# Causal attention: two sets of scores in two row halves of TensorE, and the values multiplied once a unit

## The diff under test

The number of products of parts falls from nine to six (48 rows). q and key hold their rows twice, at partitions 0 and 64, the second copy with the extra row of the maxima. Every score product is cut into 64 by 64 tiles: the maxima scores use rows 0 to 63 of the array, the reversed scores rows 64 to 127, and each makes its 128 output partitions by two products of 64. The mask products are cut in the same way. The two kinds are issued in turn within a group, after both waits. The values of a whole unit are multiplied in one go, in the next unit after its fourth group; pt holds a whole unit, twice. The transposes of the output come a unit later. The stage before it writes six copies of parts where it wrote nine, in seven DMAs a batch where it used six.

```diff
-KR = 9 * DK
+KR = 6 * DK
+UP = 64
...
-                            src = parts[:, r, m, i, :].unsqueeze(1).to_broadcast([P, 3, L])
-                            sp.dma_start(d["qk9"][m, bass.ds(b, 1), rows].rearrange("a c k h t -> (a k h) c t"), src).then_inc(out[r], 16)
-
-                    sp.wait_ge(out[r], (n + 1) * 96)
+                    for m, i, rows in ((0, 0, slice(0, 4, 3)), (0, 0, slice(5, 6)), (0, 1, slice(1, 5, 3)), (0, 2, slice(2, 3)),
+                                       (1, 0, slice(0, 3)), (1, 1, slice(3, 5)), (1, 2, slice(5, 6))):
+                        dst = d["qk6"][m, bass.ds(b, 1), rows].rearrange("a c k h t -> (a k h) c t")
...
+                    sp.wait_ge(out[r], (n + 1) * 112)
...
 NG = len(GROUPS)
-ENDS = [4, 8, 10, 11]
+ROWS = [0, 512, 896, 1152, 1280]
...
         k = Scope(nc, ctx, "a")
-        q = k.sb("q", [KR + 1, 4, HG, L], BF16)
-        key = k.sb("key", [KR + 1, 4, HG, L], BF16)
+        q = k.sb("q", [UP + KR + 1, 4, HG, L], BF16)
...
+        eye_f, eye = k.sb("eye_f", [P, 2, P]), k.sb("eye", [P, 2, P], BF16)
...
 
                 for m, dst in ((0, q), (1, key)):
-                    sp.dma_start(dst[0:KR, hg, :, :], d["qk9"][m, bass.ds(i, 1), :, :, hg * HG:(hg + 1) * HG].rearrange("a c k h t -> (a c k) h t")).then_inc(ld[hg], 16)
+                    for lo in (0, UP):
+                        src = d["qk6"][m, bass.ds(i, 1), :, :, hg * HG:(hg + 1) * HG].rearrange("a c k h t -> (a c k) h t")
+                        sp.dma_start(dst[lo:lo + KR, hg, :, :], src).then_inc(ld[hg], 16)
 
             def row(n, hg):
 
                 sp.wait_ge(top_ready, n + 1)
...
-            def scores(n, slot, g):
+            def room(n, slot, g):
+
+                if at_least(n * NG + g, 2):
+                    pe.wait_ge(maxed, n * NG + g - 1)
+                    pe.sem_inc(pe_passed, 1)
+
+            def reversed_room(n, slot, g):
+
+                if at_least(n * NG + g, 2):
+                    pe.wait_ge(raised, n * NG + g - 1)
+                    pe.sem_inc(pe_passed, 1)
+
+            def scores(n, slot, g, j, masked):
 
                 qt, h0, hn, w = max_groups(g)
-                bank = (slot * NG + g) % 2
-                if at_least(n * NG + g, 2):
-
-                    pe.wait_ge(maxed, n * NG + g - 1)
-                for j in range(hn):
-                    h, lo = h0 + j, j * w
-                    nc.tensor.matmul(psA[:, bank, lo:lo + w], q[0:KR, slot, h, qt * P:(qt + 1) * P], key[0:KR, slot, h, 0:w], start=True, stop=False)
-                    ins = nc.tensor.matmul(psA[:, bank, lo + w - P:lo + w], eye[:, :], mask[:, 0, :], start=False, stop=True)
-                ins.then_inc(scored, 1)
-
-            def reversed_scores(n, slot, g):
+                bank, lo = (slot * NG + g) % 2, j * w
+                for at in range(0, P, MQ):
+                    if masked:
+                        ins = mask_rows(psA, 0, bank, at, lo + w - P)
+                    else:
+                        ins = nc.tensor.matmul(psA[at:at + MQ, bank, lo:lo + w], q[0:KR, slot, h0 + j, qt * P + at:qt * P + at + MQ],
+                                               key[0:KR, slot, h0 + j, 0:w], start=True, stop=False, skip_group_check=True)
+                return ins
+
+            def reversed_scores(n, slot, g, j, masked):
 
                 kt, h0, hn = GROUPS[g]
                 w = (TQ - kt) * P
-                bank = (slot * NG + g) % 2
-                if at_least(n * NG + g, 2):
-
-                    pe.wait_ge(raised, n * NG + g - 1)
-                for j in range(hn):
-                    h, lo = h0 + j, j * w
-                    nc.tensor.matmul(psB[:, bank, lo:lo + w], key[:, slot, h, kt * P:(kt + 1) * P], q[:, slot, h, kt * P:L], start=True, stop=False)
-                    ins = nc.tensor.matmul(psB[:, bank, lo:lo + P], eye[:, :], mask[:, 1, :], start=False, stop=True)
-                ins.then_inc(rev_scored, 1)
+                bank, lo = (slot * NG + g) % 2, j * w
+                for at in range(0, P, MQ):
+                    if masked:
+                        ins = mask_rows(psB, UP, bank, at, lo)
+                    else:
+                        ins = nc.tensor.matmul(psB[at:at + MQ, bank, lo:lo + w], key[UP:UP + KR + 1, slot, h0 + j, kt * P + at:kt * P + at + MQ],
+                                               q[UP:UP + KR + 1, slot, h0 + j, kt * P:L], start=True, stop=False, skip_group_check=True)
+                return ins
+
+            def mask_rows(ps, row, bank, at, lo):
+
+                for half in range(at // 64, (at + MQ) // 64):
+                    ins = nc.tensor.matmul(ps[at:at + MQ, bank, lo:lo + P], eye[row:row + 64, half if MQ == P else 0, 0:MQ],
+                                           mask[row:row + 64, half, :], start=False, stop=True, skip_group_check=True)
+                return ins
+
+            def both(n, slot, g, ahead):
+
+                if ahead:
+                    room(n + 2, (slot + 2) % 4, g)
+                reversed_room(n, slot, g)
+                for j in range(GROUPS[g][2]):
+                    for masked in range(2):
+                        if ahead:
+                            up = scores(n + 2, (slot + 2) % 4, g, j, masked)
+                        down = reversed_scores(n, slot, g, j, masked)
+                if ahead:
+                    up.then_inc(scored, 1)
+                down.then_inc(rev_scored, 1)
...
-            def sum_v(n, slot, kt):
-                pe.wait_ge(raised, n * NG + ENDS[kt])
-                if kt == 0:
-                    pe.wait_ge(v_ready, n + 1)
-                    if at_least(n, 1):
-
-                        pe.wait_ge(o_copied, n)
-                for h in range(HG):
-                    ins = nc.tensor.matmul(psO[32 * h:32 * h + 32, kt * P:L], vaug[:, slot % 2, kt, h, :], pt[:, kt % 2, h, 0:L - kt * P], start=kt == 0, stop=kt == TQ - 1)
+            def sum_v(n, slot):
+
+                pe.wait_ge(raised, (n + 1) * NG)
+                pe.wait_ge(v_ready, n + 1)
+                if at_least(n, 1):
+
+                    pe.wait_ge(o_copied, n)
+                for kt in range(TQ):
+                    for h in range(HG):
+                        ins = nc.tensor.matmul(psO[32 * h:32 * h + 32, kt * P:L], vaug[:, slot % 2, kt, h, :],
+                                               pt[:, slot % 2, h, ROWS[kt]:ROWS[kt + 1]], start=kt == 0, stop=kt == TQ - 1, skip_group_check=True)
                 ins.then_inc(summed, 1)
...
-                            pe.wait_ge(ld[(hg + 2) % 4], (i + 1 + (hg >= 2)) * 32)
+                            pe.wait_ge(ld[(hg + 2) % 4], (i + 1 + (hg >= 2)) * 64)
...
-                    if ahead:
-                        scores(n + 2, (hg + 2) % 4, g)
-                    reversed_scores(n, hg, g)
-                    if g == 2 and not (first and hg == 0) and not (last and hg == 3):
-                        turn_top(n + 1, (hg + 1) % 2)
-                    if g == 4 and not (first and hg == 0):
-                        turn_o(n - 1, (hg + 1) % 2)
-                    if g == 5:
-                        sum_v(n, hg, 0)
-                    if g == 9:
-                        sum_v(n, hg, 1)
-                sum_v(n, hg, 2)
-                sum_v(n, hg, 3)
+                    both(n, hg, g, ahead)
+                    if g == 3:
+                        if not (first and hg == 0) and not (last and hg == 3):
+                            turn_top(n + 1, (hg + 1) % 2)
+                        if not (first and hg == 0):
+                            sum_v(n - 1, (hg + 3) % 4)
+                        if not (first and hg < 2):
+                            turn_o(n - 2, hg % 2)
+
+            def finish():
+                sum_v(UN - 1, 3)
+                for n in (UN - 2, UN - 1):
+                    turn_o(n, n % 2)
...
-                    if g == 5 and not (first and hg == 0):
-                        divide(i if hg else i - 1, n - 1, (hg + 3) % 4)
+                    if g == 6 and not (first and hg < 2):
+                        divide(i if hg >= 2 else i - 1, n - 2, (hg + 2) % 4)
...
-                    if g in (0, 4, 8, 10) and not (first and hg == 0 and kt < 2):
-
-                        act.wait_ge(summed, n * TQ + kt - 1)
-                    nc.scalar.activation(pt[:, kt % 2, h0:h0 + hn, 0:w], psB[:, (hg * NG + g) % 2, 0:hn * w].rearrange("p (h w) -> p h w", w=w),
+                    if g == 0 and not (first and hg < 2):
+
+                        act.wait_ge(summed, n - 1)
+                    nc.scalar.activation(pt[:, hg % 2, h0:h0 + hn, ROWS[kt]:ROWS[kt + 1]], psB[:, (hg * NG + g) % 2, 0:hn * w].rearrange("p (h w) -> p h w", w=w),
                                          ACT.Exp, scale=INV_SQRT_DK).then_inc(raised, 1)
-                    if g == 1 and not (first and hg == 0):
+                    if g == 5 and not (first and hg == 0):
...
-    dram("qk9", (2, B, 9, DK, NH, L), BF16)
+    dram("qk6", (2, B, 6, DK, NH, L), BF16)
```

(98 more changed lines are left out.)

## The computation

```python
Q = _apply_rope(proj(W_q), positions, sin, cos)
K = _apply_rope(proj(W_k), positions, sin, cos)
V = proj(W_v)
scores = jnp.einsum('bhnd,bhmd->bhnm', Q, K) / jnp.sqrt(jnp.float32(D_K))
causal = jnp.tril(jnp.ones((S, S), dtype=bool))
scores = jnp.where(causal[None, None], scores, -jnp.inf)
attn = jax.nn.softmax(scores, axis=-1)
head = jnp.einsum('bhnm,bhmd->bhnd', attn, V)
```

## The kernel as it stood

| what | before |
|---|---|
| median of three runs | 2171.09 us (2169.78 to 2172.68) |
| the profiled execution's own time | 2175.55 us |
| its span | 2174.0 us |
| first reduction of psA starts at | 1429.9 us |
| first and last of the 32 copies of psO start at | 1463.9 and 1793.1 us |
| TensorE matmul, whole span | 1349.5 us busy (62%) |
| VectorE, whole span | 1267.7 us busy (58%) |
| ScalarE, whole span | 778.3 us busy (36%) |
| mean granted TensorE clock | 0.816 of full speed |

### Profiler output for the unedited kernel

How to read it: one execution, slowest core, us unless ns; L and a number is a source line. 1 busy time by engine, 2 the same in 40 slices (tenths; PEclk the granted TensorE clock), 3 DMA queues, 4 the chain that set the end, 5 groups by cost and what they waited for, 6 DMA issues and landing times. The chain is left out here.

```text
span 2174.0 us, 68860 instructions
## 1 busy us (share of the span) xinstructions
PE 1349.5 (62%) x24586; PEld 983.2 (45%) x24586; DVE 1267.7 (58%) x2588; ACT 778.3 (36%) x1142; POOL 974.3 (45%) x1226
## 2 busy tenths in 40 slices
PE   4500015799999999999534334069999996774000
PEld 2200014588878888888423222025555545664000
DVE  5585525466666666666598588866666642221333
ACT  3553412344444444444311212015555552332000
POOL 4367844455545545555133123024444433443776
PEclk9755558999999999999855676559999998997555
DMA  2054446555556555555532143122222215996222
GB/s 58 21 173 124 121 121 200 96 95 99 99 95 103 99 92 104 97 97 101 141 109 91 45 152 121 54 70 82 80 80 79 79 42 153 303 315 200 62 66 62
DMA packets 243162, 238.03 MB, mean 109 GB/s; under 512 B 27887, under 2 KB 214701, under 8 KB 243113
## 3 DMA queue, kind: packets, MB, share of 16 engines
q1 hardware_dynamic: 207481, 171.39, 32.2%
q0 software_dynamic: 21808, 53.48, 9.7%
q10 hardware_dynamic: 13824, 12.59, 1.9%
HBM read 140.48 MB, written 99.91 MB: 111 GB/s over the span
## 5 line engine op out<-in xcount | busy, mean ns | idle before, releaser
L838 DVE TENSOR_TENSOR c_aq<-c_q,c_a 128x256 f32<-128x256 f32 x1024 | 432.3, 425 | 242.7 <-PE c_q L776 215.4
L776 PE MATMUL c_q<-c_aq,c_rot 64*64 64x128 f32 x8192 | 423.1, 271 | 3.3 <-issue 3.3
L852 ACT ACTIVATE c_a<-c_args,c_half_ln 128x1024 f32<-128x1024 f32 x258 | 287.4, 1114 | 364.9 <-PE c_args L728 364.9
L789 PE MATMUL c_ys<-c_aq,c_cy 64*64 64x256 f32 x4096 | 314.5, 377 | 0.9 <-issue 0.9
L1698 DVE TENSOR_REDUCE a_top<-a_psA 128x1 f32<-128x512 f32 (+3 forms) x352 | 216.9, 640 | 110.3 <-PE a_psA L1605 105.8
L1754 ACT ACTIVATE a_pt<-a_psB 128x512 f32<-128x512 f32 (+1 forms) x352 | 188.9, 562 | 236.1 <-PE a_psB L1619 235.4
L764 PE MATMUL c_q<-s_mv,s_st 64*64 64x128 bf16 x4104 | 257.7, 222 | 6.0 <-issue 1.2
L776 PEld LDWEIGHTS c_q<-c_aq,c_rot 64*64 64x64 f32 x8192 | 228.1, 134 | 36.3 <-issue 2.5
L721 PE MATMUL c_args<-s_alog,c_sel 64*64 64x512 bf16 x1032 | 209.3, 383 | 8.4 <-DMA s_marg<-lnp 5.4
L728 PE MATMUL c_args<-s_marg,c_sel 56*64 56x256 bf16 x2064 | 205.8, 275 | 0.0
L764 PEld LDWEIGHTS c_q<-s_mv,s_st 64*64 64x64 bf16 x4104 | 150.9, 105 | 73.6 <-issue 27.6
(11 more groups left out here) (307 smaller groups left out, 2839.5 us busy)
## 6 DMA issues: line engine op xcount, KB each, us to landing
qk<-q_parts SPq DMA_DIRECT2D x48, 384.0 KB, 3.9
hdp<-t_hparts SPq DMA_DIRECT2D x96, 128.0 KB
s_st<-st SPq DMA_DIRECT2D x128, 96.0 KB
s_mv<-hdp SPq DMA_DIRECT2D x128, 96.0 KB
s_mv<-hdp SPq DMA_DIRECT2D x256, 48.0 KB
rows<-s_zeros SPq DMA_DIRECT2D x32, 384.0 KB
x_x<-rows POOLq DMA_DIRECT2D x48, 256.0 KB, 5.7
x_w<-keys_values ACTq DMA_DIRECT2D x96, 128.0 KB, 3.7
```

Of the source, the lines that this page charges most:

```text
L776: ins = nc.tensor.matmul(q[64 * y:64 * y + 64, half, x, 0:P], rot[64 * x:64 * x + 64, slot, v, :], aq[64 * x:64 * x + 64, j % 4, y, cols], ...
L789: ins = nc.tensor.matmul(ys[64 * y:64 * y + 64, x, 0:DI], cy[64 * x:64 * x + 64, slot, y, 64 * v:64 * v + 64], aq[64 * x:64 * x + 64, j % ...
L838: nc.vector.tensor_tensor(aq[:, j % 4, :, cols], q[:, half, :, 0:P], a[:, j % RING_A, :, cols], ALU.mult).then_inc(aq_ready, 1)
L852: ins = nc.scalar.activation(a[:, at:at + 2, :, :].rearrange("p u y e -> p u (y e)"), args[:, :, :], ACT.Tanh, bias=half_ln2[:, 0:1], scal ...
```

## On the chip

The edit cost 4.3% of the run time.

The changed kernel takes 2264.89 us, median of four runs (2262.44 to 2267.86); the kernel before took 2170.45 us beside it. The ratio is 1.0434, with a 95% interval of 1.0416 to 1.0452: 94 us slower.

What follows compares the result with a forecast made beforehand. TensorE bounds attention before, VectorE after: 7.6 us plus 1.6 starving, 9.5 a unit with double waits, against 10.6. Saving 32 x 1.1 = 35 us, less about 3 for the tail and 1 for loads, gives 2141 us, range 2116 to 2168.

Steps and rivals of the forecast that it cites:

- TensorE bounding the stage before: Attention in the old kernel: TensorE, busy 72.33 of 75 us at clock 1.00, sets the 10.6 us a unit.
- halve the stream: Score and mask products in attention: four array quarters work at once, about 3.1 us a unit instead of 6.2.
- a unit of 9.2 to 9.5 us: Attention after the change: VectorE's 7.6 us plus 1.6 starving gives about 9.2, 9.5 with the double waits.
- 2.3 us of values: TensorE's value products in attention: 1,280 columns a unit at 0.21 us per 128, about 2.3 us.
- The block was forecast at about 2.8 us: Values in one block with the transposes, in each attention unit: about 2.8 us of TensorE.
- VectorE's wait at 1.6 us: At the block of values in each unit: VectorE starves for some 1.6 us, refill included.
- about 1.3 us of maxima: At the block of values: psA's two banks hold about 1.3 us of maxima for VectorE.
- the 35 that were to be saved: Attention's total gain: 32 units x 1.1 us = 35 us saved.
- The strongest way to slower: Attention: less dense TensorE loses clock, its 6.2 us a unit become about 12, ending near 2215 us; slower 0.12.
- the doubled loads at the start: Doubled loads: a loss of about 1 us.
- the fewer stores before the stage: Projections before attention: bound by VectorE, so their fewer stores give nothing.
- The 3 us for the tail: End of attention: the last unit's values wait for its last exponential, losing about 3 us.

## Looking back

### Why the prediction was wrong

The main cause of the loss is TensorE's granted clock. In the kernel before it was 1.00 from the first output copy of attention on (1463.9 us), and it is 0.71 to 0.77 on average after. With one product of 512 unused columns added behind ten of the eleven groups of a unit (attention has 32 units), and nothing else changed, the clock was 1.00 again and a unit took 11.14 us instead of 13.39. The kernel took 2196.5 us, 20 us more than the kernel before on the same chip, where the change alone took 2264.9, 94 us more. So 74 of the 94 us went with the low clock, although TensorE had more to do. About 2.0 of the 2.25 us a unit are VectorE's longer wait behind the block of values.

How it comes about: the new tiles halve the time in which TensorE makes the scores, VectorE and ScalarE need what they needed, and so TensorE waits for them between the groups, busy for 0.47 to 0.76 of each microsecond between 1660 and 1666 us where it was busy for 72.33 of 75 us. The clock falls to its lower level, from 1.00 to 0.50. Then come the values of a whole unit in one block, the densest work of the unit, at half speed: 4.29 us instead of the 2.36 that it took with the unused products added, while VectorE waits for 4.59 us and ScalarE for 4.87. The clock rises only at the block's end, for the stretch that TensorE fills worst. The Trainium skill, "TensorEngine Tiling (Array Packing)", section "PSUM Bottleneck", says that tiling speeds up the products and not the reading of their results, which may then bind; the runs agree, with 641 ns a reduction before and after. But that limit does not explain the loss: 74 of the 94 us went with the clock.

That the fall of the clock follows from TensorE's waits is shown by adding work that fills them. What of the work in a unit keeps the clock up is not shown.

Point by point:

- The forecast began with TensorE bounding the stage before, which was right: 72.33 of 75 us busy, with the two readers of its scores idle for a third of the time and more.
- That the four 64x64 products run side by side and halve the stream was right: they start within 0.01 us, and the masks follow one product's streaming time later.
- That VectorE would then set a unit of 9.2 to 9.5 us failed. The step took every term, 0.64 us a reduction, 2.3 us of values, 3.1 us of scores, at the clock of the kernel before, and left TensorE idle for a third of the time; the fall of the clock stood beside it as a rival and not in the sum. The block was forecast at about 2.8 us with the transposes, and VectorE's wait at 1.6 us. At the clock that the change really had they were 4.8 and 4.59 us, and a unit took 13.39.
- One term was too small even at the full clock. With the unused products added the block took 2.9 us as forecast (1647.08 to 1649.95), but VectorE waited 2.56 us; with the values in one block on the old scores it waited 2.61. The forecast had VectorE still busy with about 1.3 us of maxima when the block begins; with the unused products added it was through with them about 0.5 us after that (1647.58). One microsecond a unit is about 31 us, by estimate nearly all of the 35 that were to be saved. What a unit of the changed kernel would take at the full clock without added products is not shown.
- The strongest way to slower was the right mechanism, with too low a chance (0.12) and too low a time, 2215 us. It doubled TensorE's own 6.2 us a unit to about 12, as for a clock that is low throughout, and let that set the unit. The clock was in fact low for only about half of each unit, and the unit still took 13.39 us, because the block of values keeps the other engines waiting and its longer time is added to what VectorE paces: 4.3 us of values, 0.5 to 0.6 of transposes and about 8.5 of scores make 13.4.
- Of the small terms, the doubled loads at the start were forecast at about 1 us and the fewer stores before the stage at nothing: together they moved the first reduction by 0.3 us (1430.2 against 1429.9). The 3 us for the tail were not measured by themselves.
- One hint had been in the trace before. In the first 17 us of attention, where only the maxima scores are made, the clock stood at 0.50 while TensorE was busy for 1.7 to 1.95 of each 2 us, waiting for VectorE between the groups. It rose between 1456 and 1458 us, after the reversed scores (from 1448.8 us) and the values (from 1454.4) had joined them. It was the one stretch of the stage in which VectorE set the pace already, as the forecast wanted it for all of the stage. One of its windows (us; busy time of PE, PEld, DVE, ACT and POOL; clock; DMA share; GB/s):

```profile
1438.00:1440.00 2.00, 1.70 (x5) 0.39 (x6) 1.79 (x4) 0.00 (x0) 0.00 (x0) 0.50 0.00 0
```

The rivals: the change's semaphore increments behind the waits, put into the kernel before by themselves, cost it 0.27% (0.07 to 0.48). The block of values alone made it 0.6% faster. The new scores alone made it 0.76% slower, with the clock at 0.86 to 0.97. With both, but the values in four parts among the groups, it was 1.6% slower, with the clock at 0.78 to 0.87. Open is how the rest of the loss, about 20 us at full clock, divides between the added products' own work, by estimate 2.1 us a unit (TensorE is busy for 72.97 of 75 us with them), the block, which leaves VectorE idle for 2.6 us a unit, and the order "both waits before the first product". Waits carried by the 64x64 products themselves weren't tried.

### What to carry to other kernels

When a change makes an engine with a load-dependent clock faster, ask first whether it will keep that clock when it waits more. If it doesn't, the price is paid on everything else that the engine does, most where the others wait for it. Look in the trace for a stretch that already has the density that you are about to make, and read its clock. Two edits that are good or nearly neutral alone (14 us gained, 20 us lost) can be bad together (94 us lost), so time the halves and the whole.

### What the runs showed of the hardware

- Useless work can pay: 320 products without a reader took the changed kernel from 4.3% to 0.9% above the kernel before, with the clock at 1.00 instead of 0.71 to 0.77.
- Of two kernels the one with the busier TensorE had the lower clock: with the new scores alone it was busy for 58 to 61 of 75 us and the clock was 0.86 to 0.97; with the whole change, but the values in four parts among the first groups of the next unit, it was busy for 62 to 63 of 75 us and the clock was 0.78 to 0.85 (three windows of each). At the low clock the same work fills more time, so the busy share of a long window does not tell the clock.
- A longer loop body can have a step in its cost: with 1,056 filler products instead of none the instruction fetches rose from 29 to 77, and TensorE stood still for 4.4 to 5.0 us between one turn and the next; with 320 products there were 30 fetches and no such gap.
